# Two shared accumulator banks, two pairs of banks for products, and six groups split by VectorE: a compressed interaction network on one core

## Chip, cores and metric

The kernel runs on 1 core of one Trainium2 chip. The metric is the device time of one execution in microseconds (us). The engines are named PE (TensorE, matmuls), PEld (its weight loads), DVE (VectorE), ACT (ScalarE), POOL (GpSimd) and SP (SyncE, which issues most DMAs).

## What is computed

A batch of 512 rows has 39 embedding fields of 16 values each, gathered from 39 tables. Three layers follow, each of the form below, and a small dense tower.

```python
for i, S in enumerate([128, 128, 128]):
    Wr = Ws[i].reshape(39, h.shape[1], S)
    out = relu(einsum('bfd,bgd,fgs->bsd', x, h, Wr) + bs[i][None, :, None])
    h, direct = (out[:, :S // 2], out[:, S // 2:]) if i != 2 else (h, out)
    outs.append(direct)
z = concatenate(outs, axis=1).sum(axis=-1)          # (512, 256)
h = concatenate([z, dense_ctx], axis=1)             # (512, 272)
y = relu(relu(h @ W_top1 + b_top1) @ W_top2 + b_top2) @ W_top3
```

Layer 0 has h = x, so its 39 x 39 products are symmetric and the kernel forms each pair once. Everything is fp32.

## The kernel before

**Tiling.** The batch is cut into 16 chunks of 32 rows; with 16 values a row a chunk has 512 columns. A layer is a sum of matmuls over tiles: a tile is a 128 x 512 block of products of a shifted copy of x with h (layer 0: 117 rows and 7 tiles, layers 1 and 2: 20 tiles). Two tiles make a **group**, one instruction on DVE. An iteration of the main loop (chunk c) has 24 groups, numbered g: 0 to 9 are layer 1 of chunk c, 10 to 13 are layer 0 of chunk c+1 (group 13 has one tile), 14 to 23 are layer 2 of chunk c. END1 = 9 and END0 = 13 are the last groups of the first two runs. P9 is short for the product of group 9, L9 for its low part.

**Modes.** A letter per group in MODES1, MODES0 and MODES2 says how its matmuls are made. "F": DVE forms the product z in SBUF (`product`, L466) and PE multiplies in fp32, two records a tile. "G" and "V": ACT copies z to a rounded high part (`high`, L558, z_hi), an engine subtracts it from z to get the low part (z_lo), and PE makes three single-pass matmuls a tile (two on tile 7). In "G" z is in SBUF and GpSimd subtracts (`low` of GpSimd, L402). In "V" z is in PSUM (z_psum) and DVE subtracts (`low` of DVE, L476). DVE's and ACT's second operand h (x_same for layer 0, h1, h2) is in PSUM.

**Order.** Each engine runs its instructions in program order and waits on counting semaphores: z_ready (products made), z_hi_ready, z_lo_by_vector, z_lo_by_gpsimd, z_used (groups that PE has finished). DVE writes the product of each group in turn; LAG is how many groups later the low part of a V group stands. Before group 14 DVE makes all low parts that it owes and then the sum `pool2` (L490); after group 21 comes the sum `pool01` (L484). ACT runs `high` for each split group, and between them `place_same` after group 5 (the next x_same, L569), `finish2` after group 6, `finish1` after group 13 (h2 in two halves and the direct half of layer 1, L572), `finish0` after group 20 (h1 in two halves) and `finish0_direct` after group 22. GpSimd makes its low parts, and between groups 7 and 14 the ten indirect gathers of chunk c+2. SP writes what was gathered to a scratch in DRAM, copies it there, loads x_same_in and the tiles of x.

PSUM has eight banks: one accumulator per layer (acc0, acc1, acc2), two of z_psum, and x_same, h1, h2.

Of the kernel before, what the change touches and what calls it, by code (L numbers as in the profile page):

```python
# [8 lines left out]
F32 = mybir.dt.float32  # L9
# [158 lines left out]
def build(nc, table, ids, bases, dense, w0, w0_mirror, w1, w2, b0, b1, b2, wt1, bt1, wt2, bt2, wt3, out):  # L168
# [11 lines left out]
    with ctx:  # L180
# [54 lines left out]
        y_acc = h1[0:1, :]  # L235

        def top_acc(part, m):

            banks = (z_psum[:, 0, :], z_psum[:, 1, :], acc[1], x_same) if part else (acc[0], x_same)
            return banks[m % len(banks)]  # L240


        ids_loaded = sem("ids_loaded")
# [33 lines left out]
        out_written = sem("out_written")  # L277

        def made(i, g, run=None):

# [148 lines left out]
        def _(dve):  # L431
            def product(c, g, run=None):
                layer, j, n, m = group_of(g, run)
                i = c.n
                k = GROUP_ROWS[layer]

                if m != "V" or run == PROLOGUE:
                    used = last_use(Z_SLOT, i, g, run)
                    if used is not None:
                        dve.wait_ge(z_used, used)  # L440
                else:

                    lows = of_mode("V", earlier(g, run))
                    if not (isinstance(i, int) and i == 0 and lows == 0):
                        dve.wait_ge(z_lo_by_vector, i * of_mode("V") + lows)
                to = z_psum[0:k, 0:n, :] if m == "V" else z[0:k, Z_SLOT[g], 0:n, :]
                if layer == 0:
                    of = c if run == PROLOGUE else c.after(1)
                    if j == 0:
                        dve.wait_ge(x_same_ready, of.n + 1)  # L450
                    for part, (t0, _) in enumerate(PARTS0):
                        if j == t0:
                            dve.wait_ge(doubles_loaded[part], of.n * 16 + 16)
                    at, h = BUFFER[of.parity] + j, x_same[0:k, :]
                else:
                    if layer == 1 and j <= LAST_TILE < j + n:
                        dve.wait_ge(last_loaded, i * 32 + 32)
                    if layer == 1 and j in PIECE_AT:
                        p = PIECE_AT.index(j)
                        loads = 16 * sum(j <= at < (PIECE_AT + [TILES])[p + 1] for at, _, _ in SINGLES)  # L460
                        dve.wait_ge(singles_loaded[p], i * loads + loads)
                    if g in (0, END0 + 1):
                        dve.wait_ge({1: h1_ready, 2: h2_ready}[layer], i * 2 + 2)
                    at, h = j + (BUFFER[c.parity] if j < DOUBLE else 0), {1: h1, 2: h2}[layer][:, :]
                in0 = x_tiles[0:k, at:at + n, :]
                nc.vector.tensor_tensor(to, in0, h.unsqueeze(1).broadcast_to([k, n, COLS]),  # L466
                                        ALU.mult).then_inc(z_ready, 1)

            def low(i, g, run=None):
                layer, _, n, m = GROUPS[g]  # L470
# [5 lines left out]
                nc.vector.tensor_tensor(z_lo[0:k, q, 0:n, :], z_psum[0:k, 0:n, :],  # L476
                                        z_hi[0:k, q, 0:n, :].bitcast(F32), ALU.subtract)\
                    .then_inc(z_lo_by_vector, 1)

# [65 lines left out]
        def _(act):  # L545
            def high(i, g, run=None):
# [10 lines left out]
                of = z_psum[0:k, 0:n, :] if m == "V" else z[0:k, Z_SLOT[g], 0:n, :]  # L557
# [12 lines left out]

            def relu(dst, layer, p0, done):
                nc.scalar.activation(dst, acc[layer][p0:p0 + HALF, :], ACT.Relu,  # L572
                                     bias=bias[layer][p0:p0 + HALF, :]).then_inc(done, 1)

            def finish0(c):

                act.wait_ge(z_used, made(0, END0, PROLOGUE) if isinstance(c, int) and c == 0 else
                            made(c - 1, END0))
                relu(h1[0:HALF, :], 0, 0, h1_ready)
                relu(h1[HALF:, :], 0, 0, h1_ready)  # L580

            def finish0_direct(c, first=False):
                if not first:

                    act.wait_ge(pooled01_ready, c)
                relu(direct01[HALF:, :], 0, HALF, direct0_ready)

            def finish1(c):
                act.wait_ge(z_used, made(c, END1))
                relu(h2[HALF:, :], 1, HALF, h2_ready)  # L590
                relu(h2[0:HALF, :], 1, HALF, h2_ready)
                relu(direct01[0:HALF, :], 1, 0, direct1_ready)

            def finish2(c, run=None):
                act.wait_ge(z_used, made(c, len(GROUPS) - 1, run))

                nc.scalar.activation(direct2[:, :], acc[2][:, :], ACT.Relu, bias=bias[2][:, :])\  # L597
                    .then_inc(direct2_ready, 1)

            def tower_relus(part):  # L600
# [11 lines left out]
            def iteration(i, run=None, first=False):  # L612
                for g in range(len(GROUPS)):
                    if run == FINAL and g in LAYER0:
                        continue
                    high(i, g, run)
                    if g == AFTER2 and not first:
                        finish2(i - 1)
                    if g == 5 and run != FINAL:
                        place_same(i + 1)  # L620
                    if g == (END1 if run == FINAL else AFTER1):
                        finish1(i)
                        if run == FINAL:
# [40 lines left out]
            finish0(0)  # L664
            finish0_direct(0, first=True)
            iteration(0, first=True)
            with act.Fori(1, CHUNKS - 1) as i:
                iteration(i)
            iteration(CHUNKS - 1, FINAL)
            finish2(CHUNKS - 1, FINAL)  # L670
            tower_relus(1)

        @block.tensor
        def _(pe):
            def group(i, g, run=None):
                layer, j, n, m = group_of(g, run)
                k = GROUP_ROWS[layer]
                first, last = (j == (DOUBLE if layer == 2 else 0)), (g in (END1, END0, len(GROUPS) - 1))
                if m == "F":
# [4 lines left out]
                for t in range(j, j + n):  # L684
# [6 lines left out]
                        if layer and t == LAST_TILE:  # L691
                            parts = [(w_lo[:, q, :], hi), (w_hi[:, q, :], lo)]
                    for u, (w, of) in enumerate(parts):
                        final = nc.tensor.matmul(acc[layer][:, :], w, of,  # L694
                                                 start=(first and t == j and u == 0),
                                                 stop=(last and t == j + n - 1 and u == len(parts) - 1))
                final.then_inc(z_used, 1)
# [1 line left out]
            def tower(part):  # L699
# [6 lines left out]
                if part:  # L706

                    pe.wait_ge(top2_ready, 2 * part)

                def without_layer2(m):  # L710
                    at = slice(128 * m, 128 * (m + 1))
# [34 lines left out]
            def iteration(i, run=None):  # L746
                for g in range(len(GROUPS)):
                    layer = GROUPS[g][0]
                    if run == FINAL and g == END0 + 1:
# [10 lines left out]
                    group(i, g, run)  # L760

            pe.wait_ge(w0_summed, 1)
            for g in LAYER0:
                group(0, g, PROLOGUE)
# [3 lines left out]
            with pe.Fori(0, CHUNKS - 1) as i:  # L768
                iteration(i)
            iteration(CHUNKS - 1, FINAL)  # L770
            tower(1)


# [49 lines left out]
```

## Time and profile before

| | |
|---|---|
| three runs | 654.39, 655.47, 655.46 us; median 655.46 |
| the profiled execution | 654.95 us, its span 652.8 us; mean granted PE clock 0.988 |
| busy in the span | PE 606.7 us (93%), DVE 547.9 (84%), POOL 495.9 (76%), ACT 320.0 (49%) |
| chain that ended last | PE 66%, DMA 11%, POOL 10%, issue 5%, DVE 4%, ACT 3% |

The profile is that of one execution. Busy shares are averages over the span; a page of it shows what an engine waited for ("idle before, releaser"), and the timeline shows each instruction's start and length. A PE record is longer than its share of the array, since matmuls are pipelined: the distance of two starts is what one costs. The same holds on DVE and ACT, where an instruction can start a little before the one ahead of it has ended.

### The profile page before, as it was taken

What the parts mean: (1) busy time and instruction counts of PE and PEld (TensorE: products, weight loads), DVE (VectorE), ACT (ScalarE), POOL (GpSimd) and SP (SyncE); (2) the same over time, 40 slices, a digit from 0 to 9 for tenths busy, and PEclk for the clock granted to TensorE, in tenths of its full rate; (3) what the DMA queues carried; (4) which work ended last, traced back from release to release, by engine and by line L of the source; (5) the groups of instructions that cost most, each with busy time, mean ns of one, the idle gap of its engine ahead of it and who ended that gap; (6) DMA issues with size and microseconds to landing.
All of it is one profiled execution on the core that took longest, in us unless ns stands there. A gap on an engine that the chain in (4) does not pass through costs nothing.

```text
span 652.8 us, 7483 instructions
## 1 busy us (share of the span) xinstructions
PE 606.7 (93%) x2008; PEld 376.0 (58%) x2008; DVE 547.9 (84%) x517; ACT 320.0 (49%) x383; POOL 495.9 (76%) x310
## 2 busy tenths in 40 slices
PE   0076999999999999999999999999999999999998
PEld 0034566666656575656666565756566665757446
DVE  1456798989899898989898998989898989989440
ACT  1233372646455563736364555637363645555241
POOL 6534798988889798889898887988898988739041
PEclk9988999999999999999999999999999999999998
DMA  7574462546464654536364656545463646550000
GB/s 254 164 253 143 148 211 78 172 122 214 145 201 160 200 159 137 189 116 193 102 216 138 201 160 202 160 149 159 142 194 88 210 145 201 159 192 1 1 0 0
DMA packets 76808, 99.19 MB, mean 152 GB/s; under 512 B 28117, under 2 KB 31317, under 8 KB 76544
## 3 DMA queue, kind: packets, MB, share of 16 engines
q1 hardware_dynamic: 69378, 93.30, 43.5%
q0 software_dynamic: 5120, 1.29, 2.6%
q10 hardware_dynamic: 2302, 4.52, 2.1%
q14 instruction: 6, 0.05, 0.0%
q8 instruction: 2, 0.03, 0.0%
HBM read 97.80 MB, written 5.47 MB: 158 GB/s over the span
## 4 chain that ended last, share of the span: by engine, by line
PE 66%; DMA 11%; POOL 10%; issue 5%; DVE 4%; ACT 3%; SPq 2%; POOLq 0%; ACTq 0%; DVEq 0%
PE acc L694 62%; POOL gathered_x L393 6%; DMA gathered_x<-table_dram,rows 5%; POOL z_lo L402 4%; DMA x_scratch<-gathered_x 2%; DVE z L466 2%; DMA x_same_in<-x_scratch 2%; DMA x_scratch<-x_scratch 2%; ACT z_hi L558 1%; DVE z_lo L476 1%; SPq L312 1%; DVE z_psum L466 1%; PE acc L737 1%; SPq L326 1%; PE x_same L737 0%
## 5 line engine op out<-in xcount | busy, mean ns | idle before, releaser
L402 POOL TENSOR_TENSOR z_lo<-z,z_hi 128x1024 fp32r<-128x1024 f32 x144 | 342.6, 2403 | 88.8 <-ACT z_hi L558 88.8
L466 DVE TENSOR_TENSOR z<-x_tiles,h 128x1024 f32<-128x1024 f32 x240 | 282.4, 1216 | 43.5 <-ACT h L572 43.5
L694 PE MATMUL acc<-z,w_raw 128*128 128x512 f32 (+1 forms) x608 | 275.5, 599 | 35.0 <-DVE z L466 35.0
L694 PE MATMUL acc<-z_hi,w_lo 128*128 128x512 f32 x448 | 205.8, 459 | 7.6 <-DVE z_lo L476 5.8
L694 PEld LDWEIGHTS acc<-z,w_raw 128*128 128x128 f32 (+1 forms) x608 | 116.2, 192 | 158.4 <-issue 145.7
L558 ACT ACTIVATE z_hi<-z 128x1024 fp32r<-128x1024 f32 x144 | 150.8, 1059 | 101.4 <-DVE z L466 99.0
L393 POOL DMA_INDIRECT gathered_x<-table_dram,rows x160 | 152.4, 952 | 51.3 <-issue 45.9
L694 PE MATMUL acc<-z_lo,w_hi 128*128 128x512 f32 x448 | 177.8, 397 | 0.0
L694 PE MATMUL acc<-z_hi,w_hi 128*128 128x512 f32 x416 | 165.9, 399 | 0.0
L558 ACT ACTIVATE z_hi<-z_psum 128x1024 fp32r<-128x1024 f32 x80 | 81.7, 1021 | 73.2 <-DVE z_psum L466 71.8
L694 PEld LDWEIGHTS acc<-z_hi,w_lo 128*128 128x128 f32 x448 | 84.9, 189 | 51.6 <-POOL z_lo L402 17.3
L476 DVE TENSOR_TENSOR z_lo<-z_psum,z_hi 128x1024 fp32r<-128x1024 f32 x80 | 97.7, 1221 | 19.5 <-ACT z_hi L558 19.5
L466 DVE TENSOR_TENSOR z_psum<-x_tiles,h 128x1024 f32<-128x1024 f32 x80 | 98.0, 1225 | 0.6
L694 PEld LDWEIGHTS acc<-z_lo,w_hi 128*128 128x128 f32 x448 | 84.8, 189 | 20.2
L694 PEld LDWEIGHTS acc<-z_hi,w_hi 128*128 128x128 f32 x416 | 79.0, 190 | 29.8 <-issue 14.8
L572 ACT ACTIVATE h<-acc,bias 64x512 f32<-64x512 f32 x64 | 41.5, 648 | 98.7 <-PE acc L694 97.9
L466 DVE TENSOR_TENSOR z<-x_tiles,x_same 117x1024 f32<-117x1024 f32 x64 | 66.6, 1081 | 11.4 <-DMA x_tiles<-x_scratch 11.3
L572 ACT ACTIVATE direct<-acc,bias 64x512 f32<-64x512 f32 x32 | 21.9, 684 | 0.8
L490 DVE TENSOR_REDUCE pooled<-direct 128x512 f32 (+1 forms) x16 | 10.9, 680 | 8.6 <-ACT direct L597 8.6
L569 ACT ACTIVATE x_same<-x_same_in 117x512 f32<-117x512 f32 x16 | 9.6, 603 | 16.7 <-DMA x_same_in<-x_scratch 16.4
L597 ACT ACTIVATE direct<-acc,bias 128x512 f32<-128x512 f32 x16 | 10.9, 678 | 7.4 <-PE acc L694 7.4
L484 DVE TENSOR_REDUCE pooled<-direct 128x512 f32 (+1 forms) x16 | 10.9, 680 | 0.0
(47 smaller groups left out, 65.3 us busy)
## 6 DMA issues: line engine op xcount, KB each, us to landing
x_tiles<-x_scratch SPq DMA_DIRECT2D x64, 512.0 KB, 5.5
x_tiles<-x_scratch SPq DMA_DIRECT2D x32, 1024.0 KB, 5.8
x_tiles<-x_scratch SPq DMA_DIRECT2D x16, 768.0 KB, 7.6
x_tiles<-x_scratch SPq DMA_DIRECT2D x32, 128.0 KB, 6.6
x_scratch<-x_scratch SPq DMA_DIRECT2D x16, 234.0 KB
x_same_in<-x_scratch SPq DMA_DIRECT2D x48, 78.0 KB
gathered_x<-table_dram,rows POOLq DMA_INDIRECT x160, 3.3
w_raw<-w_dram ACTq DMA_DIRECT2D x2, 1280.0 KB, 7.5
```

The source lines that it names most:

```text
L312: sp.dma_start(dst, src).then_inc(scratch_copied, 16)
L393: nc.gpsimd.indirect_dma_start(gathered_x[0:n, g, :], None, table, bass.IndirectOffsetOnAxis(ap=rows[0:n, c, g:g + 1], axis=0)).then_inc(x ...
L402: nc.gpsimd.tensor_tensor(z_lo[0:k, q, 0:n, :], z[0:k, s, 0:n, :], z_hi[0:k, q, 0:n, :].bitcast(F32), ALU.subtract)\
L466: nc.vector.tensor_tensor(to, in0, h.unsqueeze(1).broadcast_to([k, n, COLS]), ALU.mult).then_inc(z_ready, 1)
L476: nc.vector.tensor_tensor(z_lo[0:k, q, 0:n, :], z_psum[0:k, 0:n, :], z_hi[0:k, q, 0:n, :].bitcast(F32), ALU.subtract)\
L484: nc.vector.tensor_reduce(pooled01[:, bass.ds(i * ROWS, ROWS)], direct01[:, :].rearrange("p (r d) -> p r d", d=DIM), AX.X, ALU.add).then_i ...
L490: nc.vector.tensor_reduce(pooled2[:, bass.ds(i * ROWS, ROWS)], direct2[:, :].rearrange("p (r d) -> p r d", d=DIM), AX.X, ALU.add).then_inc ...
L558: nc.scalar.activation(z_hi[0:k, q, 0:n, :], of, ACT.Copy)\
L569: nc.scalar.activation(x_same[0:PAIR_ROWS, :], x_same_in[:, :], ACT.Copy).then_inc(x_same_ready, 1)
L572: nc.scalar.activation(dst, acc[layer][p0:p0 + HALF, :], ACT.Relu, bias=bias[layer][p0:p0 + HALF, :]).then_inc(done, 1)
L597: nc.scalar.activation(direct2[:, :], acc[2][:, :], ACT.Relu, bias=bias[2][:, :])\
L694: final = nc.tensor.matmul(acc[layer][:, :], w, of, start=(first and t == j and u == 0), stop=(last and t == j + n - 1 and u == len(parts) ...
```

## The change

Five things are changed together.

1. Layers 0, 1 and 2 of a chunk use one accumulator bank, accs[c % 2]. PE and ACT address it by the chunk's parity, so their loops are unrolled by two with the first iteration apart, and PE waits for the relus that read a bank before it starts the next layer there.
2. x_same has no bank of its own: it is written to the bank of h2. `place_same(n)` now waits until layer 2 of chunk n-2 has its products; `finish1` gets a second wait, that the layer 0 products of the iteration (group 13) are made.
3. The two banks so freed make z_psum two pairs (PLACES = 2): V groups alternate between them, and a V product waits for the low part two V groups back and not for the last.
4. LAG is 1, so a low part of DVE stands one product later and not two.
5. The modes: layer 1 from FGVGFGVGGV to GFGGVGVGVV, layer 2 from FFFVFGGVGG to FFFGFGGVVG. An iteration has 9 G groups as before, 6 V instead of 5, and 9 F instead of 10 (4 of them layer 0).

The diff, cut to its core:

```diff
-LAG = 2
+LAG = 1
-MODES1 = "FGVGFGVGGV"
+MODES1 = "GFGGVGVGVV"
-MODES2 = "FFFVFGGVGG"
+MODES2 = "FFFGFGGVVG"
...
+PLACES = 2
+V_GROUPS = [g for g in range(len(GROUPS)) if GROUPS[g][3] == "V"]
+PLACE = {g: n % PLACES for n, g in enumerate(V_GROUPS)}
...
-        acc = {0: ps("acc0"), 1: ps("acc1"), 2: ps("acc2")}
-        z_psum = ctx.enter_context(nc.psum_tensor("z_psum", [128, 2, COLS], F32))
-        x_same = ps("x_same")
+        accs = [ps("acc0"), ps("acc1")]
+        z_psum = ctx.enter_context(nc.psum_tensor("z_psum", [128, 2 * PLACES, COLS], F32))
         h1 = ps("h1")
         h2 = ps("h2")
+        x_same = h2
...
-                    lows = of_mode("V", earlier(g, run))
+                    lows = of_mode("V", earlier(g, run)) - (PLACES - 1)
...
             def place_same(n):
                 act.wait_ge(x_same_loaded, n * 16 * SHIFTS + 16 * SHIFTS)
-                if not (isinstance(n, int) and n == 0):
-                    act.wait_ge(z_ready, made(0, END0, PROLOGUE) if isinstance(n, int) and n == 1 else
-                                made(n - 2, END0))
+                if not (isinstance(n, int) and n < 2):
+                    act.wait_ge(z_ready, made(n - 2, len(GROUPS) - 1))
+                elif n == 1:
+                    act.wait_ge(z_ready, made(0, END0, PROLOGUE))
...
-            def finish1(c):
-                act.wait_ge(z_used, made(c, END1))
+            def finish1(c, run=None):
+                act.wait_ge(z_used, made(c.n, END1))
+                if run != FINAL:
+                    act.wait_ge(z_ready, made(c.n, END0))
...
-            with act.Fori(1, CHUNKS - 1) as i:
-                iteration(i)
+            with act.Fori(1, CHUNKS - 1, 2) as i:
+                iteration(Chunk(i, 1))
+                iteration(Chunk(i + 1, 0))
...
+                acc = accs[(c.parity + (layer == 0 and run != PROLOGUE)) % 2]
...
-                    if g == N1:
+                    if g == 0:
                         pe.wait_ge(h1_ready, i * 2 + 2)
                         pe.wait_ge(direct0_ready, i + 1)
+                    if g == N1 and not first:
+                        pe.wait_ge(direct2_ready, i)
+                    if g == END0 + 1:
+                        pe.wait_ge(h2_ready, i * 2 + 2)
+                        pe.wait_ge(direct1_ready, i + 1)
```

How the change moves instructions is shown at two places. The first is ACT in the loop, from the cast of group 9 (z_hi<-z_psum) over `finish1` to the next cast. Before:

```order
L558 ACTIVATE z_hi<-z_psum 128x1024 [waits z_ready]
L572 ACTIVATE h2<-acc1,bias1 64x512 [waits z_used]
L572 ACTIVATE h2<-acc1,bias1 64x512
L572 ACTIVATE direct01<-acc1,bias1 64x512
L556 REGISTER_ALU [waits z_used]
```

Now:

```order
L567 ACTIVATE z_hi<-z_psum 128x1024 [waits z_ready]
L602 REGISTER_ALU [waits z_used]
L582 ACTIVATE h2<-acc1,bias1 64x512 [waits z_ready]
L582 ACTIVATE h2<-acc1,bias1 64x512
L582 ACTIVATE direct01<-acc1,bias1 64x512
L565 REGISTER_ALU [waits z_used]
```

The first half of h2 waits for PE as before and now also for DVE's products of layer 0.

The second place is DVE in the loop from the product of group 20 to the low part of group 21 (z_lo<-z_psum,z_hi). Before:

```order
L466 TENSOR_TENSOR z<-x_tiles,h2 128x1024 [waits z_used]
L445 REGISTER_ALU
L466 TENSOR_TENSOR z_psum<-x_tiles,h2 128x1024 [waits z_lo_by_vector]
L484 ISA [waits direct1_ready,direct0_ready]
L484 TENSOR_REDUCE pooled01<-direct01 128x32
L440 REGISTER_ALU
L466 TENSOR_TENSOR z<-x_tiles,h2 128x1024 [waits z_used]
L440 REGISTER_ALU
L466 TENSOR_TENSOR z<-x_tiles,h2 128x1024 [waits z_used]
L475 REGISTER_ALU
L476 TENSOR_TENSOR z_lo<-z_psum,z_hi 128x1024 [waits z_hi_ready]
```

Now:

```order
L475 TENSOR_TENSOR z<-x_tiles,h2 128x1024 [waits z_used]
L454 REGISTER_ALU
L475 TENSOR_TENSOR z_psum<-x_tiles,h2 128x1024 [waits z_lo_by_vector]
L493 ISA [waits direct1_ready,direct0_ready]
L493 TENSOR_REDUCE pooled01<-direct01 128x32
L454 REGISTER_ALU
L475 TENSOR_TENSOR z_psum<-x_tiles,h2 128x1024 [waits z_lo_by_vector]
L484 REGISTER_ALU
L485 TENSOR_TENSOR z_lo<-z_psum,z_hi 128x1024 [waits z_hi_ready]
```

The low part of group 21 stood behind the products of groups 22 and 23, and now stands behind that of group 22 alone, which is itself a product in z_psum.

## Rows read from the trace of the kernel before

**Rows 1.** Busy time in a stretch of 36 us (us, busy, instructions by engine).
```profile
300.00:336.00 36.00, 36.00 (x122) 22.62 (x121) 33.84 (x32) 19.42 (x23) 31.07 (x20) 1.00 0.53 164
```
**Rows 2.** Waits over the span: total us, times, longest.
```profile
DVE z L466 <- ACT h L572: 43.5, 17, 5.1
...
PEld acc L694 <- POOL z_lo L402: 17.3, 45, 2.5
```
**Rows 3.** Timeline of PE, one chunk: start, length, instruction, count.
```profile
307.64 0.40 PE L694 MATMUL acc<-z_hi,w_hi 128*128 128x512 f32 x1
...
311.37 1.88 PE L694 MATMUL acc<-z,w_raw 128*128 128x512 f32 x4
...
320.33 11.32 PE L694 MATMUL acc<-z,w_raw 117*128 117x512 f32 x26
...
331.72 0.40 PE L694 MATMUL acc<-z_hi,w_hi 128*128 128x512 f32 x1
```
**Rows 4.** Timeline of DVE, same chunk, from pool2 to L21.
```profile
319.16 0.68 DVE L490 TENSOR_REDUCE pooled<-direct 128x512 f32 x1
321.97 3.48 DVE L466 TENSOR_TENSOR z<-x_tiles,h 128x1024 f32<-128x1024 f32 x3 [2.12 <-ACT h L572]
325.37 1.22 DVE L466 TENSOR_TENSOR z_psum<-x_tiles,h 128x1024 f32<-128x1024 f32 x1
...
329.89 1.21 DVE L466 TENSOR_TENSOR z<-x_tiles,h 128x1024 f32<-128x1024 f32 x1
331.02 1.22 DVE L466 TENSOR_TENSOR z_psum<-x_tiles,h 128x1024 f32<-128x1024 f32 x1
332.15 0.68 DVE L484 TENSOR_REDUCE pooled<-direct 128x512 f32 x1
332.75 2.35 DVE L466 TENSOR_TENSOR z<-x_tiles,h 128x1024 f32<-128x1024 f32 x2
335.01 1.22 DVE L476 TENSOR_TENSOR z_lo<-z_psum,z_hi 128x1024 fp32r<-128x1024 f32 x1
```
**Rows 5.** Timeline of ACT, same chunk.
```profile
320.53 1.33 ACT L572 ACTIVATE h<-acc,bias 64x512 f32<-64x512 f32 x2 [5.34 <-PE acc L694]
...
326.62 1.02 ACT L558 ACTIVATE z_hi<-z_psum 128x1024 fp32r<-128x1024 f32 x1 [4.05 <-DVE z_psum L466]
...
331.14 1.06 ACT L558 ACTIVATE z_hi<-z 128x1024 fp32r<-128x1024 f32 x1 [1.20 <-DVE z L466]
332.11 1.31 ACT L572 ACTIVATE h<-acc,bias 64x512 f32<-64x512 f32 x2
333.35 1.01 ACT L558 ACTIVATE z_hi<-z_psum 128x1024 fp32r<-128x1024 f32 x1
```
**Rows 6.** Groups by line and form: busy us, mean ns, idle before.
```profile
L402 POOL TENSOR_TENSOR z_lo<-z,z_hi 128x1024 fp32r<-128x1024 f32 x144 | 342.6, 2403 | 88.8 <-ACT z_hi L558 88.8
...
L466 DVE TENSOR_TENSOR z<-x_tiles,x_same 117x512 f32<-117x512 f32 x16 | 10.9, 681 | 0.0
```
**Rows 7.** Timeline of DVE: L6 of chunk 0, P14 of chunks 0, 14, 15.
```profile
59.79 1.23 DVE L476 TENSOR_TENSOR z_lo<-z_psum,z_hi 128x1024 fp32r<-128x1024 f32 x1 [6.41 <-ACT z_hi L558]
...
71.11 3.48 DVE L466 TENSOR_TENSOR z<-x_tiles,h 128x1024 f32<-128x1024 f32 x3 [3.71 <-ACT h L572]
...
573.16 3.48 DVE L466 TENSOR_TENSOR z<-x_tiles,h 128x1024 f32<-128x1024 f32 x3 [2.14 <-ACT h L572]
...
608.71 3.48 DVE L466 TENSOR_TENSOR z<-x_tiles,h 128x1024 f32<-128x1024 f32 x3 [4.62 <-ACT h L572]
```
**Rows 8.** Timelines of DVE and ACT, last chunk: P9, its cast, L9.
```profile
599.90 1.23 DVE L466 TENSOR_TENSOR z_psum<-x_tiles,h 128x1024 f32<-128x1024 f32 x1
602.28 1.23 DVE L476 TENSOR_TENSOR z_lo<-z_psum,z_hi 128x1024 fp32r<-128x1024 f32 x1 [1.15 <-ACT z_hi L558]
...
601.22 1.03 ACT L558 ACTIVATE z_hi<-z_psum 128x1024 fp32r<-128x1024 f32 x1 [1.16 <-DVE z_psum L466]
```
**Rows 9.** Chain that ended last: first gather of a chunk, landing of its x_same_in.
```profile
353.33 0.97 POOL gathered_x L393
...
379.21 2.06 DMA x_same_in<-x_scratch
```

More of the change, by code:

```diff
@@ L226, in build @@
         y_sb = sb("y_sb", [1, BATCH])
-        acc = {0: ps("acc0"), 1: ps("acc1"), 2: ps("acc2")}
-        z_psum = ctx.enter_context(nc.psum_tensor("z_psum", [128, 2, COLS], F32))
-        x_same = ps("x_same")
+        accs = [ps("acc0"), ps("acc1")]
+        z_psum = ctx.enter_context(nc.psum_tensor("z_psum", [128, 2 * PLACES, COLS], F32))
         h1 = ps("h1")
         h2 = ps("h2")
-        y_acc = h1[0:1, :]
+        x_same = h2
+        y_acc = accs[0][0:1, :]
         def top_acc(part, m):
-            banks = (z_psum[:, 0, :], z_psum[:, 1, :], acc[1], x_same) if part else (acc[0], x_same)
-            return banks[m % len(banks)]
+            return z_psum[:, m, :] if part else (accs[0], h1)[m % 2]
         ids_loaded = sem("ids_loaded")
@@ L441, in product @@
                 else:
-                    lows = of_mode("V", earlier(g, run))
-                    if not (isinstance(i, int) and i == 0 and lows == 0):
+                    lows = of_mode("V", earlier(g, run)) - (PLACES - 1)
+                    if not (isinstance(i, int) and i == 0 and lows <= 0):
                         dve.wait_ge(z_lo_by_vector, i * of_mode("V") + lows)
-                to = z_psum[0:k, 0:n, :] if m == "V" else z[0:k, Z_SLOT[g], 0:n, :]
+                to = in_psum(g)[0:k, 0:n, :] if m == "V" else z[0:k, Z_SLOT[g], 0:n, :]
                 if layer == 0:
@@ L475, in low @@
                 dve.wait_ge(z_hi_ready, split_made(i, g, "GV", run))
-                nc.vector.tensor_tensor(z_lo[0:k, q, 0:n, :], z_psum[0:k, 0:n, :],
+                nc.vector.tensor_tensor(z_lo[0:k, q, 0:n, :], in_psum(g)[0:k, 0:n, :],
                                         z_hi[0:k, q, 0:n, :].bitcast(F32), ALU.subtract)\
@@ L569, in place_same, with relu @@
                 nc.scalar.activation(x_same[0:PAIR_ROWS, :], x_same_in[:, :], ACT.Copy).then_inc(x_same_ready, 1)
-            def relu(dst, layer, p0, done):
-                nc.scalar.activation(dst, acc[layer][p0:p0 + HALF, :], ACT.Relu,
+            def relu(dst, c, layer, p0, done):
+                nc.scalar.activation(dst, accs[c.parity][p0:p0 + HALF, :], ACT.Relu,
                                      bias=bias[layer][p0:p0 + HALF, :]).then_inc(done, 1)
             def finish0(c):
[L577 to L580, printed above, removed]
+                act.wait_ge(z_used, made(0, END0, PROLOGUE) if isinstance(c.n, int) and c.n == 0 else
+                            made(c.n - 1, END0))
+                relu(h1[0:HALF, :], c, 0, 0, h1_ready)
+                relu(h1[HALF:, :], c, 0, 0, h1_ready)
@@ L582, in finish0_direct @@
             def finish0_direct(c, first=False):
                 if not first:
-                    act.wait_ge(pooled01_ready, c)
-                relu(direct01[HALF:, :], 0, HALF, direct0_ready)
-            def finish1(c):
-                act.wait_ge(z_used, made(c, END1))
-                relu(h2[HALF:, :], 1, HALF, h2_ready)
-                relu(h2[0:HALF, :], 1, HALF, h2_ready)
-                relu(direct01[0:HALF, :], 1, 0, direct1_ready)
+                    act.wait_ge(pooled01_ready, c.n)
@@ L594, in finish2 @@
+                relu(direct01[HALF:, :], c, 0, HALF, direct0_ready)
+            def finish1(c, run=None):
+                act.wait_ge(z_used, made(c.n, END1))
+                if run != FINAL:
+                    act.wait_ge(z_ready, made(c.n, END0))
+                relu(h2[HALF:, :], c, 1, HALF, h2_ready)
+                relu(h2[0:HALF, :], c, 1, HALF, h2_ready)
+                relu(direct01[0:HALF, :], c, 1, 0, direct1_ready)
             def finish2(c, run=None):
-                act.wait_ge(z_used, made(c, len(GROUPS) - 1, run))
@@ L597, in finish2 @@
-                nc.scalar.activation(direct2[:, :], acc[2][:, :], ACT.Relu, bias=bias[2][:, :])\
+                act.wait_ge(z_used, made(c.n, len(GROUPS) - 1, run))
+                nc.scalar.activation(direct2[:, :], accs[c.parity][:, :], ACT.Relu, bias=bias[2][:, :])\
                     .then_inc(direct2_ready, 1)
@@ L610, in tower_relus, with iteration @@
                                          bias=bt2_sb[:, m:m + 1]).then_inc(top2_ready, 1)
-            def iteration(i, run=None, first=False):
+            def iteration(c, run=None, first=False):
                 for g in range(len(GROUPS)):
@@ L615, in iteration @@
                         continue
-                    high(i, g, run)
+                    high(c.n, g, run)
                     if g == AFTER2 and not first:
-                        finish2(i - 1)
+                        finish2(c.after(-1))
                     if g == 5 and run != FINAL:
-                        place_same(i + 1)
+                        place_same(c.n + 1)
                     if g == (END1 if run == FINAL else AFTER1):
-                        finish1(i)
+                        finish1(c, run)
                         if run == FINAL:
@@ L626, in iteration @@
                     if g == AFTER0 and run != FINAL:
-                        finish0(i + 1)
+                        finish0(c.after(1))
                     if g == AFTER_DIRECT0 and run != FINAL:
-                        finish0_direct(i + 1)
+                        finish0_direct(c.after(1))
             act.wait_ge(ids_loaded, 32)
@@ L663, in _ @@
             place_same(0)
-            finish0(0)
-            finish0_direct(0, first=True)
-            iteration(0, first=True)
-            with act.Fori(1, CHUNKS - 1) as i:
-                iteration(i)
-            iteration(CHUNKS - 1, FINAL)
-            finish2(CHUNKS - 1, FINAL)
+            finish0(Chunk(0))
+            finish0_direct(Chunk(0), first=True)
+            iteration(Chunk(0), first=True)
+            with act.Fori(1, CHUNKS - 1, 2) as i:
+                iteration(Chunk(i, 1))
+                iteration(Chunk(i + 1, 0))
+            iteration(Chunk(CHUNKS - 1), FINAL)
+            finish2(Chunk(CHUNKS - 1), FINAL)
             tower_relus(1)
@@ L674, in _, with group @@
         def _(pe):
-            def group(i, g, run=None):
+            def group(c, g, run=None):
                 layer, j, n, m = group_of(g, run)
+                i = c.n
+                acc = accs[(c.parity + (layer == 0 and run != PROLOGUE)) % 2]
                 k = GROUP_ROWS[layer]
@@ L693, in group @@
                     for u, (w, of) in enumerate(parts):
-                        final = nc.tensor.matmul(acc[layer][:, :], w, of,
+                        final = nc.tensor.matmul(acc[:, :], w, of,
                                                  start=(first and t == j and u == 0),
@@ L708, in tower @@
                     pe.wait_ge(top2_ready, 2 * part)
+                else:
+                    pe.wait_ge(direct0_ready, CHUNKS)
+                    pe.wait_ge(z_ready, made(CHUNKS - 1, END1, FINAL))
                 def without_layer2(m):
@@ L744, in tower, with iteration @@
                 last.then_inc(y_acc_ready, 1)
-            def iteration(i, run=None):
+            def iteration(c, run=None, first=False):
+                i = c.n
                 for g in range(len(GROUPS)):
@@ L767, in _ @@
             pe.wait_ge(w_lo_ready, len(split_list) + 4)
-            with pe.Fori(0, CHUNKS - 1) as i:
-                iteration(i)
-            iteration(CHUNKS - 1, FINAL)
+            iteration(Chunk(0), first=True)
+            with pe.Fori(1, CHUNKS - 1, 2) as i:
+                iteration(Chunk(i, 1))
+                iteration(Chunk(i + 1, 0))
+            iteration(Chunk(CHUNKS - 1), FINAL)
             tower(1)
```

9 lines of the change are left out of this document (6 added, 3 removed).

## The prediction

> **What bounds the kernel now.** I read the busy time of a stretch first, then the waits, then the timelines of one chunk engine by engine. In a stretch of 36 us in the middle PE is busy for all of it, DVE for 33.84, POOL for 31.07 [rows 1]. The waits agree: DVE waits 43.5 us in all for ACT's h, which ACT makes from what PE has just finished, and PE's own waits for GpSimd's low parts come to 17.3 us over 45 times [rows 2]. So PE sets the pace, and DVE, with two microseconds to spare in a chunk, is close behind.
>
> The pace is the distance between the product of group 14 (P14, DVE's first after h2) in two chunks. It starts at 71.11 in chunk 0 and at 573.16 in chunk 14 [rows 7]: 502.05 / 14 = **35.86 us a chunk**. PE's work explains it. Sixteen single-pass matmuls lie between 307.64 and 311.37, 0.233 each; 26 fp32 records lie between 320.33 and 331.49 (0.233 before 331.72), 0.429 each [rows 3]. A chunk has 19 F tiles of two records and 82 single passes (28 split tiles of three, less two): 38 x 0.429 + 82 x 0.233 = 16.3 + 19.1 = 35.4 us. The missing 0.4 are its waits.
>
> **What the change does to PE.** One F group of four records, 1.72 us, becomes a split group of six passes, 1.40 us: -0.32 us a chunk, so 35.1. Its new waits on relus (h1, direct0, direct1, direct2) are for instructions that ACT issues many groups ahead of PE; the nearest is direct1, a relu behind h2, while PE has layer 0 to do (14 records, 6.0 us). I cost them at nothing.
>
> **What it does to DVE.** A sixth low part is added. DVE's instructions of 1024 columns last 1.22 us but start 1.13 apart: three products from 321.97 to 325.37, two from 332.75 to 335.01 [rows 4]. So +1.13 us a chunk. The Trainium skill, page "VectorE: DVE Perf Modes", section "The DRAIN you can't avoid", says that the next operation does not start until the pipe is empty, and only names exceptions; by it the added one would cost 1.22, an estimate of 14 x 0.09 = 1.3 us more in all. The 1.13 of the rows stands.
>
> DVE's round, written out as the new program orders it, is a chain that returns to itself, since `finish1` now waits for P13:
> - P14 to P23 and P0 to P12, 23 products, and 6 low parts: 29 x 1.13 = 32.8 us.
> - pool01: 332.15 to 332.75 [rows 4], 0.6 us.
> - P13 to P14. P13 lasts 0.68 [rows 6]. ACT starts 0.03 after a product ends (325.37 + 1.22 to 326.62), and from the first half of h2 to P14 it is 320.53 to 321.97 [rows 4, 5], 1.44 us. Together 2.15 us. Before, the relus waited for PE alone, and P13 and pool2 (0.6 us, 319.16 and on) ran beside it. pool2 now lies inside the 2.15.
> - **L21.** Behind P20 DVE has P20, P21, pool01 and P22: 3 x 1.13 + 0.6 = 3.99 us until it reaches L21. ACT casts group 20 first, then makes both halves of h1 (`finish0`), then casts group 21: from P20's start at 329.89 [rows 4] to that cast at 333.35, 3.46, plus 1.01 for the cast [rows 5], plus 0.03 from a cast's end to a low part (601.22 + 1.03 to 602.28) [rows 8]: 4.50 us. L21 stalls 0.51 us. Before, P23 stood in between too and covered it. L22 has two instructions between and is covered.
> - **L4, L6, L8** now stand one product behind their own. The way through ACT is 1.25 + 1.02 + 0.03 = 2.30 by [rows 4, 5] (325.37 to 326.62), and 2.38 where it was walked whole [rows 8], against 2 x 1.13 = 2.26. A stall of 0.04 to 0.12 each; I take 0.08, the middle, 0.24 for three. L9 has L8 and P10 between and is covered.
>
> Sum: 32.8 + 0.6 + 2.15 + 0.51 + 0.24 = **36.3 us a chunk**, with bounds 36.1 (no short stalls) and 36.5 (0.12 each, and 0.1 more on the way to the relu). That is over PE's 35.1 and over the present 35.86. The second pair of banks takes a wait off P9, which started late behind L6 by some 0.1; that is in the 29 x 1.13 already.
>
> **Does PE finish layer 1 before P13?** It needs L9's end and one group of 1.40; P13 ends three products and 0.68 behind L9's start, 4.1 us, against 1.2 + 1.4. GpSimd could hold it back: it has nine low parts and ten gathers as before, and low 23, 0, 2, 3, 5 and 7 follow one another. The cast of 23 ends 14.7 us after P14 (P20 at 6.8, L21 at 11.3, P23 at 12.4, then 1.2 and 1.1); six times 2.40 [rows 6] end at 29.2, and groups 7, 8 and 9 at 33.4. P13 ends at 36.3 - 2.15 + 0.68 = 34.8. So P13 is last, by 1.4 us. PE then idles about 1.2 us a chunk.
>
> **The z ring and SP.** Of F and G groups there are 18, so each slot is used again six such groups later; the nearest such wait (P16 behind group 10) is met 3 us early. The gathers now stand behind five low parts of layer 1 and not behind group 8's as well. From the first gather to x_same_in is 353.33 to 381.27, 27.9 us [rows 9]; started 29.2 after P14 that is 20.9 in the next chunk, ahead of the cast of group 5, which ends at about 22.9. So `place_same` does not wait, with 2 us in hand. Its new wait for layer 2 of the chunk before is long met.
>
> **The ends.** In chunk 0 ACT is held by x_same's DMA until L6 at 59.79 [rows 7]. From L6's start the new order reaches P8 after 1.13, L8 2.34 behind P8, and then P10, L9, P11, P12 and P13: 1.13 + 2.34 + 5 x 1.13 = 9.1, so P13 starts at 68.9 and P14 2.15 later, at 71.1, as now. In the last chunk there is no layer 0; from P14 of chunk 14 to that of 15 is 35.55 now [rows 7], and PE's 33.4 to 33.9 plus relus of 1.5 gives about the same. The tower keeps two banks in turn, then four. The further cast and low part of weights at the start lie before x_same arrives. All of this I cost at nothing.
>
> So 14 x (36.3 - 35.86) = +6.2 us on the profiled execution's 654.95: **661.1 us**. The median of the three runs is 0.5 us above that execution, so against it the sum is +0.9%. With 36.1 and 36.5 it is 658.3 and 663.9.
>
> **The rivals.**
> - *PE stays the bound, and the change is a gain.* If the relus of h2 still waited for PE and not for P13, the pace would be 35.1 and whatever PE waits: between none and today's 0.4, 35.1 to 35.5. 14 x -0.36 to -0.76 is -5 to -11, 644 to 650 us. For it: PE is busy all the time now. Against it: DVE's round would have to be over 0.8 us shorter than its rows make it, and 35.6 of it (products, low parts, pool01, the way through h2) holds no stall that I estimated. It decides from a DVE round of 35.5 down. Chance 0.10.
> - *No change.* DVE's round comes out at 35.75 to 35.95, when L21 does not stall (ACT makes h1's halves sooner or beside). 654 to 656.8 us. Chance 0.08.
> - *A second wait in the round.* `place_same` stands ahead of the cast of group 6, and L6 and all of DVE behind it. If x_same_in lands more than 2 us later than 27.9 allows, each microsecond goes on every chunk; with 0.3 to 1 us that is 4 to 14 us more, 665 to 675. For it: the transfers were on the chain that ended last in some chunks. Against it: the round is longer than now and the gathers start sooner in it. Chance 0.12.
> - *As forecast*, 658 to 664 us: 0.70.
>
> **Numbers.** A difference of 0.2% (1.3 us) is about what a measurement of this kernel can tell from none. Faster is the first rival, 0.10; same the second, 0.08; slower the rest, 0.82. For eight times in ten the range takes all of the forecast, the upper part of "no change" and the lower half of the second wait: 656 to 667 us.
>
> **What would show it.** Right: in the waits, DVE's wait for ACT's h stays near 1.0 us a chunk but ACT's h is released by DVE z and no longer by PE; a new wait of DVE's z_lo for ACT's z_hi, some 0.75 us a chunk, most of it at L21; PE with gaps of about 1.2 us a chunk behind GpSimd's low parts at groups 23 and 0; P14 36.3 apart. Wrong: PE without gaps and h released by PE (the first rival), or ACT waiting at x_same for its DMA (the third).

## The result, and the profile after

The changed kernel took 663.08 us (median of 4, 662.09 to 664.12) against 655.47 before: a ratio of 1.0118, 95% interval 1.0094 to 1.0141. Its profiled execution took 663.81 us, with a span of 661.6. The forecast was 661.1 us, slower, for a round of VectorE through h2: a chain of waits that returns to itself once a chunk.

First the busy time of the engines in a long stretch of the middle, 400 us (busy and instructions of PE, PEld, DVE, ACT and POOL, then granted clock, DMA share and GB/s); before, PE was busy for 399.54 of the same 400:

```profile
150.00:550.00 400.00, 392.73 (x1347) 251.60 (x1346) 385.84 (x354) 225.62 (x254) 339.08 (x210) 1.00 0.52 164
```

PE now stands still for 7.3 us of it, at the full clock, and DVE has gained ten. The waits say for whom (total us, times, longest); they answer to [rows 2]:

```profile
ACT h L582 <- DVE z L475: 79.2, 15, 5.3
...
DVE z L475 <- ACT h L582: 21.6, 17, 4.1
...
PEld acc L709 <- POOL z_lo L411: 22.4, 32, 1.3
PE acc L709 <- POOL z_lo L411: 16.5, 16, 6.4
DVE z_lo L485 <- ACT z_hi L567: 16.2, 16, 9.9
```

ACT's relus of h were released by PE before and are released by DVE in 15 chunks now. DVE waits half as long as before for h, because the relus start as soon as DVE itself is done. A wait of DVE for ACT's casts has become regular (16 times; the longest is in the first chunk), and PE waits for GpSimd.

The round itself, in the timeline of DVE from P4 of one chunk (309.93) to L21; it answers to [rows 4]:

```profile
309.93 1.22 DVE L475 TENSOR_TENSOR z_psum<-x_tiles,h 128x1024 f32<-128x1024 f32 x1
311.06 1.22 DVE L475 TENSOR_TENSOR z<-x_tiles,h 128x1024 f32<-128x1024 f32 x1
312.24 1.23 DVE L485 TENSOR_TENSOR z_lo<-z_psum,z_hi 128x1024 fp32r<-128x1024 f32 x1
...
322.56 2.94 DVE L475 TENSOR_TENSOR z<-x_tiles,h 117x1024 f32<-117x1024 f32 x3
325.41 0.68 DVE L499 TENSOR_REDUCE pooled<-direct 128x512 f32 x1
326.96 8.01 DVE L475 TENSOR_TENSOR z<-x_tiles,h 128x1024 f32<-128x1024 f32 x7 [0.87 <-ACT h L582]
334.89 1.22 DVE L475 TENSOR_TENSOR z_psum<-x_tiles,h 128x1024 f32<-128x1024 f32 x1
336.02 0.68 DVE L493 TENSOR_REDUCE pooled<-direct 128x512 f32 x1
336.61 1.22 DVE L475 TENSOR_TENSOR z_psum<-x_tiles,h 128x1024 f32<-128x1024 f32 x1
338.25 1.22 DVE L485 TENSOR_TENSOR z_lo<-z_psum,z_hi 128x1024 fp32r<-128x1024 f32 x1 [0.42 <-ACT z_hi L567]
```

A pitch is the distance from one instruction's start to the next one's, 1.13 here. P11, P12 and P13 are the three of 322.56; P13 starts two pitches later, at 324.82, and P14 at 326.96: 2.14 us. L21 starts 1.64 behind P22 and not 1.13: a stall of 0.51. L4 stands 1.18 behind P5, a stall of 0.05. ACT's side of the same place answers to [rows 5]:

```profile
325.53 1.33 ACT L582 ACTIVATE h<-acc,bias 64x512 f32<-64x512 f32 x2 [5.28 <-DVE z L475]
...
335.97 1.31 ACT L582 ACTIVATE h<-acc,bias 64x512 f32<-64x512 f32 x2
337.21 1.92 ACT L567 ACTIVATE z_hi<-z_psum 128x1024 fp32r<-128x1024 f32 x2
```

The first line is `finish1`, idle for 5.28 us and let go by DVE's P13 (end 325.50), not by PE. The second is `finish0`, with the casts of groups 21 and 22 behind it.

P14 of chunks 0, 14 and 15, against [rows 7]:

```profile
73.15 8.01 DVE L475 TENSOR_TENSOR z<-x_tiles,h 128x1024 f32<-128x1024 f32 x7 [1.53 <-ACT h L582]
...
580.71 8.01 DVE L475 TENSOR_TENSOR z<-x_tiles,h 128x1024 f32<-128x1024 f32 x7 [0.87 <-ACT h L582]
...
616.38 6.88 DVE L475 TENSOR_TENSOR z<-x_tiles,h 128x1024 f32<-128x1024 f32 x6 [4.10 <-ACT h L582]
```

So the 8.8 us between the two spans divide like this:

| stretch | before | after | difference |
|---|---|---|---|
| to P14 of chunk 0 | 71.11 | 73.15 | +2.04 |
| 14 chunks | 502.05 (35.86 each) | 507.56 (36.25 each) | +5.51 |
| P14 of chunk 14 to that of 15 | 35.55 | 35.67 | +0.12 |
| to the end of the span | 44.09 | 45.22 | +1.13 |

The first and the last line are taken up under "The ends", behind the experiments.

### The profile page after: what moved, and what is told of

It reads as the page before. It is cut to its first block, busy times and chain, and to the rows that moved or that the text cites. A ratio compares the mean times of both kernels' runs of the same rounds, so it can differ in the third digit from the quotient of the medians.

```text
span 661.6 us, 7561 instructions
## 1 busy us (share of the span) xinstructions
PE 604.6 (91%) x2040; PEld 382.6 (58%) x2040; DVE 569.1 (86%) x534; ACT 339.5 (51%) x400; POOL 493.3 (75%) x310
## 4 chain that ended last, share of the span: by engine, by line
PE 25%; DVE 23%; issue 20%; POOL 14%; ACT 8%; DMA 8%; DVEq 1%; SPq 1%; POOLq 0%; ACTq 0%
PE acc L709 21%; DVE z L475 19%; POOL z_lo L411 10%; ACT z_hi L567 4%; POOL gathered_x L402 4%; ACT h L582 3%; DVE z_lo L485 3%; DMA gathered_x<-table_dram,rows 3%; DMA x_scratch<-gathered_x 2%; DVE z_psum L475 1%; DMA x_tiles<-x_scratch 1%; DMA x_same_in<-x_scratch 1%; DMA x_scratch<-x_scratch 1%; PE z_psum L755 1%; PE acc L755 1%
## 5 line engine op out<-in xcount | busy, mean ns | idle before, releaser
L475 DVE TENSOR_TENSOR z<-x_tiles,h 128x1024 f32<-128x1024 f32 (+2 forms) x288 | 326.7, 1185 | 47.4 <-ACT h L582 21.6
L709 PE MATMUL acc<-z,w_raw 128*128 128x512 f32 (+1 forms) x544 | 245.3, 599 | 31.8 <-DVE z L475 31.8
L709 PE MATMUL acc<-z_hi,w_lo 128*128 128x512 f32 x480 | 213.5, 445 | 21.6 <-POOL z_lo L411 16.5
L709 PE MATMUL acc<-z_lo,w_hi 128*128 128x512 f32 x480 | 190.4, 397 | 0.0
L709 PEld LDWEIGHTS acc<-z,w_raw 128*128 128x128 f32 (+1 forms) x544 | 104.1, 192 | 145.7 <-issue 137.0
L709 PE MATMUL acc<-z_hi,w_hi 128*128 128x512 f32 x448 | 178.2, 398 | 0.0
L485 DVE TENSOR_TENSOR z_lo<-z_psum,z_hi 128x1024 fp32r<-128x1024 f32 x96 | 117.3, 1223 | 16.3 <-ACT z_hi L567 16.2
L475 DVE TENSOR_TENSOR z_psum<-x_tiles,h 128x1024 f32<-128x1024 f32 x96 | 115.7, 1221 | 0.0
L567 ACT ACTIVATE z_hi<-z_psum 128x1024 fp32r<-128x1024 f32 x96 | 96.5, 1021 | 29.2 <-DVE z_psum L475 26.2
L579 ACT ACTIVATE h<-x_same_in 117x512 f32<-117x512 f32 x16 | 9.6, 602 | 19.5 <-DMA x_same_in<-x_scratch 19.2
```

Of the source, the lines that this page charges most:

```text
L485: nc.vector.tensor_tensor(z_lo[0:k, q, 0:n, :], in_psum(g)[0:k, 0:n, :], z_hi[0:k, q, 0:n, :].bitcast(F32), ALU.subtract)\
L709: final = nc.tensor.matmul(acc[:, :], w, of, start=(first and t == j and u == 0), stop=(last and t == j + n - 1 and u == len(parts) - 1))
```

## The experiments

Theory 1 is that of the prediction: VectorE's round, closed by `finish1`'s wait for P13, sets the pace. Theory 2: the shared bank costs its wait wherever it stands. Theory 3: GpSimd's low parts hold TensorE. Theory 4: the shared accumulators, their waits and the unrolled loops cost the time. The times of before stand beside each in the table at the end of this section.

**1. One part alone: x_same in the bank of h2, on the kernel before.** `finish1` gets its second wait and `place_same` its wait for layer 2, as in the change; modes, LAG and accumulators stay, and the tower takes the spare bank where it took that of x_same.

```diff
-        x_same = ps("x_same")
         h2 = ps("h2")
+        x_same = h2
+        spare = ps("spare")
...
-            def finish1(c):
+            def finish1(c, run=None):
                 act.wait_ge(z_used, made(c, END1))
+                if run != FINAL:
+                    act.wait_ge(z_ready, made(c, END0))
```

> The kernel before with one part of the change alone: x_same in the bank of h2, with the wait of finish1 for P13; orders, modes and the three accumulators stay (the eighth bank is spare). Theory 1 (VectorE's round through P13, the relus of h2 and P14 sets the pace of the changed kernel): here VectorE's round is 28 x 1.13 + 0.6 + 2.15 + 0.1 = 34.5 us, below TensorE's 35.86, and P13 ends some 1.3 us before the relus start, so nothing changes: 654 to 657 us. Theory 2 (the shared bank costs its wait wherever it stands, 0.95 us a chunk): 14 x 0.95 = 13 us more, 668. Theory 3 (GpSimd's low parts in front of the chunk, groups 23 and 0, hold TensorE, and set the pace of the changed kernel): 654 to 657 as well.

657.40 us, ratio 1.0015 (1.0001 to 1.0030), 0.4 us over the range expected by theory 1. Theory 2 falls: its 13 us are not there. In the trace the relus are still released by PE. What is there is small and regular: the relus start 0.28 us behind PE's first record of layer 0 (322.32), where it was 0.20 before (320.33 to 320.53, [rows 3] and [rows 5]), DVE's wait for h is 2.21 us a chunk and not 2.12 [rows 4], and P14 repeats at 35.87 (324.03 to 359.90):

```profile
322.32 3.17 PE L699 MATMUL acc<-z,w_raw 117*128 117x512 f32 x7
...
322.60 1.33 ACT L575 ACTIVATE h<-acc,bias 64x512 f32<-64x512 f32 x2 [5.42 <-PE acc L699]
...
324.03 3.48 DVE L467 TENSOR_TENSOR z<-x_tiles,h 128x1024 f32<-128x1024 f32 x3 [2.21 <-ACT h L575]
359.90 3.48 DVE L467 TENSOR_TENSOR z<-x_tiles,h 128x1024 f32<-128x1024 f32 x3 [2.20 <-ACT h L575]
```

Most chunks take 35.88 here and took 35.81 before (the 35.86 of before is a mean that has three chunks of 36.0 to 36.1 in it). So a second wait that is long met costs some 0.07 us on the path, by 14 chunks an estimate of 1 us in all.

**2. The wait taken out of the changed kernel: x_same in the bank of h1.** The relus of h1 then follow the last reader of x_same, P13, by seven products, and `finish1` waits for TensorE alone again. The close handover of the shared bank is now that from P9, the last reader of h1, over the copy of x_same to P10.

```diff
-        x_same = h2
+        x_same = h1
...
-                if not (isinstance(n, int) and n < 2):
-                    act.wait_ge(z_ready, made(n - 2, len(GROUPS) - 1))
-                elif n == 1:
-                    act.wait_ge(z_ready, made(0, END0, PROLOGUE))
+                if not (isinstance(n, int) and n == 0):
+                    act.wait_ge(z_ready, made(n - 1, END1))
...
-                if run != FINAL:
-                    act.wait_ge(z_ready, made(c.n, END0))
...
-                    if g == 5 and run != FINAL:
+                    if g == 8 and run != FINAL:
                         place_same(c.n + 1)
```

> The changed kernel with x_same in the bank of h1 in place of that of h2: place_same stands after group 8 and waits for P9, the last reader of h1; finish1 waits for TensorE alone again. Theory 1: the round loses P13's 2.15 us on the way to P14 and gets back 1.19 (P13 and pool2), 36.25 - 0.95 = 35.3 us, and TensorE's own 35.1 with some waits is then the bound: 35.2 to 35.6 a chunk, 663.1 - 14 x 0.65 to 1.05 = 648 to 654 us. Theory 3: the order of GpSimd's work is unchanged, so the pace is: 661 to 664. Theory 4 (the shared accumulators, their waits and the unrolled loops cost the time): 661 to 664.

647.67 us, ratio 0.9885 (0.9860 to 0.9910): faster than both kernels. Theories 3 and 4, as they stand, fall. The new handover holds nobody up: the copy (0.60) starts as P9 ends (377.32 + 2.35) and runs beside L8, and P10 starts on DVE's own pitch.

```profile
377.32 2.35 DVE L475 TENSOR_TENSOR z_psum<-x_tiles,h 128x1024 f32<-128x1024 f32 x2
379.63 1.23 DVE L485 TENSOR_TENSOR z_lo<-z_psum,z_hi 128x1024 fp32r<-128x1024 f32 x1
380.77 1.21 DVE L475 TENSOR_TENSOR z<-x_tiles,h 117x1024 f32<-117x1024 f32 x1
...
379.70 0.60 ACT L575 ACTIVATE h<-x_same_in 117x512 f32<-117x512 f32 x1
```

But the pace is 35.67, over the 35.2 to 35.6 expected, and the time still came out just under the 648 to 654, because P14 of chunk 0 now starts at 65.71 and not 73.15: an effect of the edit that I had not seen, and that experiment 7 takes apart. What 35.67 is made of can be read from this run. ACT (cast of group 23, then the relus), GpSimd, and PE at group 3:

```profile
364.87 1.06 ACT L567 ACTIVATE z_hi<-z 128x1024 fp32r<-128x1024 f32 x1 [0.81 <-DVE z L475]
385.44 1.33 ACT L578 ACTIVATE h<-acc,bias 64x512 f32<-64x512 f32 x2 [4.19 <-PE acc L702]
```

```profile
366.01 14.23 POOL L411 TENSOR_TENSOR z_lo<-z,z_hi 128x1024 fp32r<-128x1024 f32 x6 [1.97 <-ACT z_hi L567]
```

```profile
375.56 0.19 PEld L702 LDWEIGHTS acc<-z_hi,w_lo 128*128 128x128 f32 x1 [0.38 <-POOL z_lo L411]
```

P14 is at 351.20, the cast of group 23 starts 13.67 later, GpSimd begins low 23 at 366.01 and ends its fourth low part (23, 0, 2, 3) at 375.50, PE begins group 3 at 375.57 and runs without a gap to the end of layer 1, the relus start at 385.44, and P14 comes 1.43 later: 35.67 in all. This is a second ring, through all four engines (theory 5). In the changed kernel it lay just under the first.

**3. The stall of L21 taken out by moving h1's relus later.**

```diff
-AFTER0 = END0 + RING
+AFTER0 = END0 + 9
...
-AFTER_DIRECT0 = AFTER0 + 2
+AFTER_DIRECT0 = AFTER0
```

> The changed kernel with the two relus of h1 (finish0) behind the cast of group 22 and not behind that of group 20; the direct half follows them. Theory 1: L21 no longer stalls behind the relus, 0.42 us of the round go: 36.25 - 0.42 = 35.83 a chunk, 663.1 - 5.9 = 657 us; h1 is ready some 1 us before P0. Theories 3 and 4: 661 to 664.

658.77 us, ratio 1.0044 (1.0027 to 1.0061), with P14 every 35.95 us. The sign is that of theory 1, the size is short: 0.30 of the 0.42 a chunk that was expected. The relus of h2 wait for PE again and no longer for DVE's P13, so another chain has become the longest; the next run shows which.

```profile
358.59 1.33 ACT L582 ACTIVATE h<-acc,bias 64x512 f32<-64x512 f32 x2 [5.48 <-PE acc L709]
```

**4. Both**, the diffs of experiments 2 and 3 together.

> Both edits together: x_same in the bank of h1 and finish0 behind the cast of group 22. Theory 1: VectorE's round is about 34.9 us and no longer the longest; TensorE's 35.1 and its waits for GpSimd set the pace, 35.1 to 35.5: 647 to 652 us, below both kernels and a little below the run with x_same in h1 alone. Theory 3: 661 to 664. Theory 4: 661 to 664.

651.08 us, ratio 0.9921 (0.9899 to 0.9944), P14 every 35.87. The time lies in the range, but the expectation was wrong: the run is slower than experiment 2 and not a little faster. L21's stall is gone, but `finish0` now stands, with the direct relu, ahead of the cast of group 23. P14 is at 319.15:

```profile
330.98 1.32 ACT L578 ACTIVATE h<-acc,bias 64x512 f32<-64x512 f32 x2
332.32 0.68 ACT L578 ACTIVATE direct<-acc,bias 64x512 f32<-64x512 f32 x1
333.03 1.06 ACT L567 ACTIVATE z_hi<-z 128x1024 fp32r<-128x1024 f32 x1
```

That cast starts 13.88 behind P14 and not 13.67: +0.2 on the second ring, and 35.67 + 0.2 is the 35.87 measured. Experiment 3 has the same order of the casts and the second wait of `finish1` as well (+0.07 by experiment 1): 35.95 measured, 35.94 added up. So the second ring, and not the first, was the bound there.

**5. The relus of h1 where ScalarE is idle, with x_same in h1.** Between the casts of groups 17 and 19 ACT had 1.2 us free, and layer 0 is done by then.

```diff
-AFTER0 = END0 + RING
+AFTER0 = END0 + 4
...
-AFTER_DIRECT0 = AFTER0 + 2
+AFTER_DIRECT0 = END0 + RING + 2
```

> x_same in the bank of h1 (as in the run before) and finish0 between the casts of groups 17 and 19, where ScalarE is idle for 1.2 us. What the runs with x_same in h1 showed: P14 to P14 is 35.67 us, a ring through VectorE up to P23, its cast (13.65 us after P14), four low parts of GpSimd (23, 0, 2, 3), TensorE from group 3 to the end of layer 1, and the relus. If that ring (theory 5) is the bound there, taking L21's stall of 0.42 out without delaying the cast of group 23 shortens it to 35.2, and TensorE's own 35.1 is next: 35.1 to 35.3 a chunk, 647.7 - 14 x 0.4 to 0.55 = 640 to 642 us. If finish0's place does not matter but the ring is GpSimd's alone: 646 to 649.

641.78 us, ratio 0.9778 (0.9752 to 0.9804), the fastest. P14 comes every 35.16 us (525.68 to 560.84 below), and PE is busy for all of the 400 us:

```profile
150.00:550.00 400.00, 400.00 (x1393) 261.18 (x1393) 396.68 (x364) 234.60 (x262) 350.12 (x215) 1.00 0.53 168
```

```profile
525.68 8.00 DVE L475 TENSOR_TENSOR z<-x_tiles,h 128x1024 f32<-128x1024 f32 x7 [0.31 <-ACT h L578]
560.84 8.00 DVE L475 TENSOR_TENSOR z<-x_tiles,h 128x1024 f32<-128x1024 f32 x7 [0.31 <-ACT h L578]
```

That is PE's own 35.1 of the prediction: with the first ring opened and the second shortened by L21's stall, the modes of the change give their 0.3 us of matmul time a chunk, and PE's waits for GpSimd cost it hardly any. The second ring is no slack one, though: 35.67 less the stall of 0.51 is 35.16 too, and the two bounds lie too close together to be told apart here.

**6. The same move on the changed kernel**, the diff of experiment 5 with x_same left in the bank of h2.

> The changed kernel, x_same still in the bank of h2, with finish0 between the casts of groups 17 and 19. Theory 1: VectorE's round is 36.25 less the 0.42 of L21, 35.83 a chunk, and the ring through GpSimd (35.2 + 0.1) is shorter: 663.1 - 5.9 = 657 us. It should come out 0.1 us a chunk below the run with finish0 after group 22 (35.95), where the ring through GpSimd held. If L21's stall were covered by other waits: 661 to 664.

655.36 us, ratio 0.9992 (0.9978 to 1.0006): no difference from before. P14 repeats at 35.73 (71.92 in chunk 0, 572.13 in chunk 14), 0.52 below the changed kernel, and L21 follows P22 by 1.13:

```profile
331.67 1.22 DVE L475 TENSOR_TENSOR z_psum<-x_tiles,h 128x1024 f32<-128x1024 f32 x1
332.80 1.21 DVE L485 TENSOR_TENSOR z_lo<-z_psum,z_hi 128x1024 fp32r<-128x1024 f32 x1
```

The expectation took L21's 0.42 from the idle time that the timeline names; the stall counted start to start is 0.51, as the prediction had it, since an instruction that does not wait starts 0.09 before the one ahead ends. As expected, the pace lies below that of experiment 3.

**7. The first chunk alone.** `place_same` behind group 8 in chunk 0, elsewhere behind group 5.

```diff
-                    if g == 5 and run != FINAL:
+                    if g == (8 if first else 5) and run != FINAL:
```

> The changed kernel with place_same after group 8 and not after group 5 in the first chunk alone; all other chunks as they were. In the first chunk ScalarE waits for x_same_in's DMA until 60.2 and holds the cast of group 6 and VectorE's L6 behind it. Behind group 8 it holds P10 alone: P14 of chunk 0 at about 67.6 and not 73.2, so 663.1 - 5.5 = 657.6 us, with the same 36.25 a chunk. If the start is not on the path to the end: 661 to 664.

656.85 us, ratio 1.0029 (1.0011 to 1.0046), some 6 us below the changed kernel. P14 of chunk 0 is at 66.86, and the pace stays at 36.25. The start is on the path to the end: 6.3 us earlier there (73.15 to 66.86), 6.2 less in the time. About 6 of the 15 us between the changed kernel and experiment 2 are of this kind and have nothing to do with the ring.

| kernel | us | before, beside it | ratio (95%) | P14 to P14 |
|---|---|---|---|---|
| changed | 663.08 | 655.47 | 1.0118 (1.0094 to 1.0141) | 36.25 |
| 1, h2's bank on the kernel before | 657.40 | 656.67 | 1.0015 (1.0001 to 1.0030) | 35.88 |
| 2, x_same in h1 | 647.67 | 656.67 | 0.9885 (0.9860 to 0.9910) | 35.67 |
| 3, h1's relus later | 658.77 | 656.67 | 1.0044 (1.0027 to 1.0061) | 35.95 |
| 4, both | 651.08 | 656.67 | 0.9921 (0.9899 to 0.9944) | 35.87 |
| 5, x_same in h1, h1's relus early | 641.78 | 655.68 | 0.9778 (0.9752 to 0.9804) | 35.16 |
| 6, h1's relus early | 655.36 | 655.68 | 0.9992 (0.9978 to 1.0006) | 35.73 |
| 7, first chunk | 656.85 | 655.68 | 1.0029 (1.0011 to 1.0046) | 36.25 |

## Why the prediction was right

**The round.** Forecast 36.3 us a chunk, measured 36.25. Its terms: the pitch of 1.13 held for every product and low part; P13 to P14, 2.15 forecast, 2.14 measured; the stall of L21, 0.51 both times; the three short stalls were taken at 0.08 each and are 0.05. So the lower of the two bounds, read from a cast in the middle of the run, was nearly right, and the 2.38 of the last chunk was not typical. The wait of 0.75 us a chunk that was to show all four shows as 0.42 in the list of waits (16.2 less the first chunk's 9.9, over 15), since the short stalls leave no idle time there and L21's 0.51 leaves 0.42. That the sum agrees to 0.05 is in small part luck: the short stalls give 0.09 less, and 29 pitches, each a few thousandths over 1.13, give as much back. The Trainium skill ("VectorE: DVE Perf Modes", "The DRAIN you can't avoid") says that the next operation does not start until the pipe is empty, and then that one which is not held starts earlier. The first sentence alone, as the prediction priced it, would put 1.22 on each; the rows show 1.13 before and after, which fits the second.

**What closes it.** Experiment 1 shows that the wait of `finish1` alone is covered, experiment 2 that in the changed kernel it is what binds, and experiment 6 that L21's stall lies in the same round with all of its size. The loss is of the combination: the new order makes VectorE's work long enough that P13 comes after the end of layer 1, and only then does the shared bank have a price. Of what makes that work long, only L21's stall was taken out by itself; the 1.13 of the sixth low part was not.

**PE's side.** The forecast had PE done with layer 1 before P13 by 1.4 us. The second ring gives the margin as run: 36.25 less 35.67, or 0.6 us. The changed kernel's own trace says the same: PE starts layer 0 at 360.98, relus that wait for PE alone follow by 0.20 (320.33 to 320.53 in the rows of before), and these start at 361.78.

```profile
346.60 0.51 PE L709 MATMUL acc<-z_hi,w_lo 128*128 128x512 f32 x1 [0.66 <-POOL z_lo L411]
...
360.98 3.60 PE L709 MATMUL acc<-z,w_raw 117*128 117x512 f32 x8
...
361.78 1.33 ACT L582 ACTIVATE h<-acc,bias 64x512 f32<-64x512 f32 x2 [5.28 <-DVE z L475]
```

I had worked that ring out (low 23 to 7, then three groups) but let PE resume at group 7, where it in fact is held at groups 0 and 3 and runs dense from group 3. The estimate was 0.8 too kind; the conclusion stood, but this is why taking the first ring away gave 35.67 and not PE's 35.1. The gaps of about 1.2 us a chunk that were to show it came at other groups than the 23 and 0 named: counted start to start, 0.93 at group 0 (the first line above) and 0.18 at group 3.

**The ends.** These were costed at nothing and came to 3.3 us in the profiled execution (2.04, 0.12 and 1.13 in the table of stretches); the chunks took 0.7 less than forecast, and the two make the 2.7 by which its 663.81 lies over 661.1. P14 of chunk 0 was worked out as 11.25 behind L6; it is 11.38 behind it. But L6 itself started at 61.77 and not at 59.79 [rows 7], since x_same_in landed 2 us later. Its copy by ACT starts at 58.22 before and at 60.20 after, but at 60.17 in experiment 1, which has the order of the kernel before, at 59.46 to 60.66 in experiments 2 to 4, and at 58.96 to 60.76 in experiments 5 to 7: the landing varies between executions, and I do not put it down to the change. With one profile of each kernel, this is not shown. The 1.1 us at the end go with the granted clock, which falls from the upper of its two levels (2.4 GHz) to the lower (1.2 GHz) while the tower of the last chunk runs on its 32 columns: 0.54 in the three microseconds from 653 to 656, 0.87 at the same place before (645.3 to 648). The order of the last chunk does not decide it: at that distance behind P14, experiment 2, whose last chunk has the order of the changed kernel, had 1.00 (637.5 to 640.5) and took 43.1 us from that P14 to the end; experiment 7 had 0.56 (646.5 to 649.5) and took 45.1. What does, was not tried.

**The rivals.** The condition of the first, relus that wait for PE and not for P13, is what experiments 2 and 5 bring about. Experiment 2's 647.7 lies in the 644 to 650 given for it, but only with the 6 us of the first chunk; its pace of 35.67 lies over the 35.1 to 35.5, since the second ring holds it. Experiment 5's 35.16 lies inside, and its 641.8 below, by the first chunk again. "No change" is experiment 6: it needed L21 not to stall, as that rival said, and came to 35.73 and 655.4. A late x_same_in did not show in the middle chunks.

## What to carry to other kernels

Before a bank is shared, write the in-order engine's work between the two uses as a round that returns to itself, with every cross-engine handover at its measured length, and compare that with the pace: the same wait cost about 1 us in one order of work and 8 to 9 in another (663.1 to 647.7, less the 6 of the first chunk; by the pace, 14 x 0.58). Share a bank where the reading engine has other work between the last read and the first use of what is written next: here h1, with L8 between P9 and P10 and a copy of 0.60 us, and not h2, with one sum of 0.6 us between P13 and P14 and 1.44 us of relus. Where an engine runs several kinds of work in order, put a short job into the gap it already has rather than between a producer and a consumer that wait for each other: 1.3 us of relus (the two halves of h1) made 35.87, 35.67 or 35.16 us a chunk by their place alone (651.1, 647.7 and 641.8 us).

## What the runs showed of the hardware

A wait for a second semaphore that had long been met still cost about 0.07 us on the path, seen in the relus of h2: they started 0.28 us behind PE's first record of layer 0 with it and 0.20 without (experiment 1 and the kernel before), and the pace was 35.95 with it and 35.87 without (experiments 3 and 4). ScalarE started 0.03 us after the end of the product of VectorE that it waited for (325.50 to 325.53); VectorE started 0.03 us after the end of a cast to SBUF [rows 8] and 0.10 after that of the relus of h2 in PSUM (325.53 + 1.33 to 326.96). With such distances VectorE's round could be added up from the rows of the kernel before to within 0.1 us of what was measured.
